# Layer 0 of a two-layer model on one core: the place of the attention's output product, and of VectorE's sum, statistics and normalisations, in the slots of the stream

## What was changed

The output product's two halves are issued behind value products one and two steps later (in one step where the next group is a cross group), always into the second bank, while each group's bank is now given by its place in the batch. VectorE takes the sum a step or two later than before, one tile's statistics per step, the aggregation after that, and normalises one tile per step, ahead of the reciprocals. For the cross attention of the last two batches the statistics of the second tile, the aggregation and the two normalisations keep closer together. The helper `at` gives what is due in a step. All arithmetic stays the same.

```diff
@@ -353,14 +353,38 @@
         units, events = 0, 0
         for i, (kind, b, g) in enumerate(self.groups):
             before = self.groups[i - 1] if i > 0 else None
-            if before is not None and before[0] == "self" and before[2] == 3:
-                self.output_at[i] = (before[1], units, events)
+            output = before is not None and before[0] == "self" and before[2] == 3
+            if output:
+                self.output_at[i] = (before[1], units, events + 1)
                 units += 1
-                events += 1
             self.unit.append(units)
             self.event.append(events)
             units += self.closes(i)
-            events += 1
+            events += 1 + output
+
+        self.taken, self.measured, self.combined, self.applied = {}, {}, {}, {}
+        for i, (b, unit, event) in self.output_at.items():
+            first = 2 * i + self.LAG
+            taken, measured, combined = ((first + 5, (first + 7, first + 8), first + 9) if b < 3
+                                         else (first + 4, (first + 5, first + 5), first + 5))
+            self.taken[i] = taken
+            self.combined[0, b] = combined
+            for n in range(2):
+                self.measured[2 * b + n, unit] = measured[n]
+                self.applied[0, 2 * b + n] = combined + 2 + n
+        for i, (kind, b, g) in enumerate(self.groups):
+            if kind == "cross":
+                stored = 2 * i + self.LAG + 4
+                last = b >= 2 and g == 1
+                self.measured[2 * b + g, self.unit[i]] = stored if last else stored + 2 - g
+                if g == 1:
+                    self.combined[1, b] = stored if last else stored + 1
+                    for n in range(2):
+                        self.applied[1, 2 * b + n] = self.combined[1, b] + 2 + (0 if last else n)
+
+    def at(self, of, step):
+
+        return [key for key, when in of.items() if when == step]
 
     def closes(self, i):
         kind, b, g = self.groups[i]
@@ -372,6 +396,14 @@
 
     def kind(self, t):
         return self.groups[t // 2][0]
+
+    def bank(self, i):
+        kind, b, g = self.groups[i]
+        return g if kind == "cross" else g // 2
+
+    def bank_is_free(self, i):
+
+        return self.unit[i] - (2 if self.bank(i) == 0 and i in self.output_at else 1)
 
     def width(self, t):
         return 3 * P if self.kind(t) == "self" else 4 * P
@@ -484,7 +516,7 @@
                 if kt == 0:
                     pe.wait_ge(s["copied_a"], 2 * i + 2)
                     pe.wait_ge(s["copied_v"], 2 * i + 2)
-                    need(pe, s["stored"], plan.unit[i] - 1)
+                    need(pe, s["stored"], plan.bank_is_free(i))
                     if kind == "cross" and i == 0:
                         pe.wait_ge(loads["ctxT"], 16)
                 for n in range(4):
@@ -496,23 +528,24 @@
                     else:
                         v, at = CT[:, b, kt, g * P + n * 32:g * P + (n + 1) * 32], 0
                         p = PT[:, i % 2, n, kt * S:(kt + 1) * S]
-                    last = nc.tensor.matmul(psO[rows, plan.unit[i] % 2, at:S], v, p,
+                    last = nc.tensor.matmul(psO[rows, plan.bank(i), at:S], v, p,
                                             start=(kt == 0 and plan.opens(i)), stop=(kt == 1 and plan.closes(i)),
                                             skip_group_check=True)
                 if kt == 1:
                     last.then_inc(s["mixed"], 1)
 
-            def output(i):
+            def output(i, t):
                 b, unit, event = plan.output_at[i]
-                if b == 0:
-                    pe.wait_ge(loads["wo0"], 16)
-                pe.wait_ge(s["stored"], unit)
-                for t in range(2):
-                    for j in range(2):
-                        last = nc.tensor.matmul(psO[:, unit % 2, t * D:(t + 1) * D],
-                                                AT[:, 2 * b + j, t * P:(t + 1) * P], WO0[:, j, :],
-                                                start=(j == 0), stop=(j == 1))
-                last.then_inc(s["mixed"], 1)
+                if t == 0:
+                    if b == 0:
+                        pe.wait_ge(loads["wo0"], 16)
+                    pe.wait_ge(s["stored"], unit)
+                for j in range(2):
+                    last = nc.tensor.matmul(psO[:, 1, t * D:(t + 1) * D],
+                                            AT[:, 2 * b + j, t * P:(t + 1) * P], WO0[:, j, :],
+                                            start=(j == 0), stop=(j == 1))
+                if t == 1:
+                    last.then_inc(s["mixed"], 1)
 
             def x_turn(p):
                 pe.wait_ge(s["cross_x"], 2 * p + 2)
@@ -606,9 +639,10 @@
                     turn(t - LT)
                 m = t - LT - 2
                 if 0 <= m < slots:
-                    if m % 2 == 0 and m // 2 in plan.output_at:
-                        output(m // 2)
                     mix(m)
+                    for t_out, at in ((0, m - 1), (1, m - 1 if plan.kind(m) == "cross" else m - 2)):
+                        if at % 2 == 0 and at // 2 in plan.output_at:
+                            output(at // 2, t_out)
                 if t == slots - 1:
                     x_turn(0)
                     x_turn(1)
@@ -684,42 +718,37 @@
                 unit = plan.unit[i]
                 dve.wait_ge(s["mixed"], plan.event[i] + 1)
                 if kind == "self":
-                    nc.vector.tensor_copy(AT[:, 2 * b + g // 2, :], psO[:, unit % 2, 0:S]).then_inc(s["stored"], 1)
+                    nc.vector.tensor_copy(AT[:, 2 * b + g // 2, :], psO[:, plan.bank(i), 0:S]).then_inc(s["stored"], 1)
                 else:
                     if b == 0 and g == 0:
                         dve.wait_ge(loads["gamma"], 16)
                     last = nc.vector.scalar_tensor_tensor(
-                        out=R[:, 2 * b + g, :], in0=psO[:, unit % 2, 0:S], scalar=GM[:, 0:1], in1=X[:, 2 * b + g, :],
-                        op0=ALU.mult, op1=ALU.add)
+                        out=R[:, 2 * b + g, :], in0=psO[:, plan.bank(i), 0:S], scalar=GM[:, 0:1],
+                        in1=X[:, 2 * b + g, :], op0=ALU.mult, op1=ALU.add)
                     last.then_inc(s["stored"], 1)
-                    if g == 1:
-                        dve.wait_ge(s["stored"], unit + 1)
-                        measure(1, b)
 
             def take(i):
                 b, unit, event = plan.output_at[i]
                 if b == 0:
                     dve.wait_ge(loads["x"], 16)
                 dve.wait_ge(s["mixed"], event + 1)
-                nc.vector.tensor_tensor(R[:, 2 * b:2 * b + 2, :], psO[:, unit % 2, :].rearrange("p (t d) -> p t d", t=2),
+                nc.vector.tensor_tensor(R[:, 2 * b:2 * b + 2, :], psO[:, 1, :].rearrange("p (t d) -> p t d", t=2),
                                         X[:, 2 * b:2 * b + 2, :], ALU.add).then_inc(s["stored"], 1)
-                dve.wait_ge(s["stored"], unit + 1)
-                measure(0, b)
-
-            def measure(which, b):
-                for t in (2 * b, 2 * b + 1):
-                    last = nc.vector.bn_stats(stats[:, t, :], R[:, t, :])
-                link(last)
+
+            def measure(t, after):
+                dve.wait_ge(s["stored"], after + 1)
+                link(nc.vector.bn_stats(stats[:, t, :], R[:, t, :]))
+
+            def combine(which, b):
                 for t in (2 * b, 2 * b + 1):
                     last = nc.vector.bn_aggr(mv[:, which, t, :], stats[:, t, :])
                 last.then_inc(s["has_var"], 1)
                 roots.append((which, b))
 
-            def apply(which, b):
-                dve.wait_ge(s["has_rstd"], roots.index((which, b)) + 1)
-                for t in (2 * b, 2 * b + 1):
-                    nc.vector.tensor_scalar(X[:, t, :], R[:, t, :], mv[:, which, t, 0:1], rstd[:, which, t:t + 1],
-                                            ALU.subtract, ALU.mult).then_inc(s["cross_x" if which else "self_x"], 1)
+            def apply(which, t):
+                dve.wait_ge(s["has_rstd"], roots.index((which, t // 2)) + 1)
+                nc.vector.tensor_scalar(X[:, t, :], R[:, t, :], mv[:, which, t, 0:1], rstd[:, which, t:t + 1],
+                                        ALU.subtract, ALU.mult).then_inc(s["cross_x" if which else "self_x"], 1)
 
             def quantise1(p):
                 on = slice(2 * p, 2 * p + 2)
@@ -772,28 +801,30 @@
                 dve.wait_ge(ln.has_std, n + 1)
                 chain(nc.vector.reciprocal(ln.rstd[:, tiles], ln.std[:, tiles]))
 
-            due = {}
             for t in range(steps):
                 if t < slots and plan.kind(t) == "cross":
                     peak(t)
+                for which, tile in plan.at(plan.applied, t):
+                    apply(which, tile)
                 if 0 <= t - 1 < slots:
                     invert(t - 1)
                 if t < slots and plan.kind(t) == "self":
                     peak(t)
```

(25 more changed lines are left out.)

## What the kernel has to compute

```python
x = _layernorm(x + _L0_attn_ref(x, Wq, Wk, Wv, Wo))          # causal self attention, 16 heads, output product Wo
x = _layernorm(x + _L0_xattn_ref(x, ctx_2048, ctx_2048, gamma))   # cross attention, 8 heads, gamma * ret
x = _layernorm(x + _L0_ffn_ref(x, w_up, w_down))             # ternary weights, Hadamard rotations
x = _layernorm(x + _L1_attn_ref(...))                        # layer 1, as before and after the change
x = _layernorm(x + _L1_xattn_ref(...))
x = _layernorm(x + _L1_ffn_ref(...))
```

## Baseline

| | |
|---|---|
| median of 3 runs | 812.45 us (810.34 to 812.76) |
| the profiled execution | 810.87 us, its span 809.1 us |
| TensorE busy | 719.5 us, 89% of the span |
| VectorE busy | 585.2 us, 72% |
| ScalarE busy | 462.9 us, 57% |
| GpSimd busy | 394.9 us, 49% |

### Profiler output for the unedited kernel

How to read it: one execution, slowest core, us unless ns; L and a number is a source line. 1 busy time by engine, 2 the same in 40 slices (tenths; PEclk the granted TensorE clock), 3 DMA queues, 4 the chain that set the end, 5 groups by cost and what they waited for, 6 DMA issues and landing times. The chain is left out here.

```text
span 809.1 us, 19661 instructions
## 1 busy us (share of the span) xinstructions
PE 719.5 (89%) x6512; PEld 469.1 (58%) x6512; DVE 585.2 (72%) x2061; ACT 462.9 (57%) x1488; POOL 394.9 (49%) x344
## 2 busy tenths in 40 slices
PE   6999898998779999999999999998895689999944
PEld 3766666666665444455556555787674545555523
DVE  2756877697796777799999998342346567778756
ACT  2378777675422100399999997100334377888844
POOL 4445654564002566677777776000730146777620
PEclk9999999999998999999999999999996589999987
DMA  9600000000001667610000000430368524454445
GB/s 319 223 2 2 1 2 1 2 1 1 1 1 31 168 154 189 168 37 2 2 2 2 2 2 2 190 149 21 107 251 217 155 80 140 142 159 144 142 123 180
DMA packets 41202, 71.13 MB, mean 88 GB/s; under 512 B 7872, under 2 KB 30028, under 8 KB 40240
## 3 DMA queue, kind: packets, MB, share of 16 engines
q1 hardware_dynamic: 29664, 49.27, 19.3%
q0 software_dynamic: 4896, 11.95, 5.0%
q10 hardware_dynamic: 6544, 8.67, 4.0%
HBM read 41.01 MB, written 9.84 MB: 63 GB/s over the span
## 5 line engine op out<-in xcount | busy, mean ns | idle before, releaser
L1432 ACT ACTIVATE a_room<-a_room,a_nm 128x257 f32<-128x257 f32 x256 | 126.9, 499 | 74.3 <-DVE a_nm L1269 74.1
L1473 POOL TENSOR_TENSOR a_room<-a_room,a_rd 128x1024 f32<-128x1024 f32 x64 | 121.1, 1893 | 46.7 <-DVE a_rd L1277 46.7
L1269 DVE CUSTOM_DVE_ANT_0 a_room<-a_ps,table,NSK 128x256 f32<-128x256 f32 x256 | 111.2, 472 | 0.8 <-PE a_ps L1125 0.8
L838 ACT ACTIVATE l_Pr<-l_Sm,l_nm 128x128 f32<-128x128 f32 (+1 forms) x192 | 88.3, 461 | 32.9 <-DVE l_nm L658 18.9
L924 POOL TENSOR_TENSOR l_Pr<-l_Pr,l_rd 128x256 f32<-128x256 f32 (+1 forms) x80 | 81.9, 1041 | 46.8 <-DVE l_rd L672 46.6
L1125 PEld LDWEIGHTS a_ps<-room 64*128 64x128 f32 x512 | 44.1, 186 | 53.2 <-DVE a_nm L1269 45.6
L1125 PE MATMUL a_ps<-room 64*128 64x256 f32 x512 | 72.3, 402 | 0.6 <-DVE a_nm L1269 0.5
L1247 DVE SCALAR_TENSOR_TENSOR a_room<-a_ps,BQK,table 128x512 f32<-128x512 f32 x80 | 56.4, 746 | 19.1 <-PE a_ps L1206 19.1
L1206 PE MATMUL a_ps<-a_room,W 128*128 128x512 f32 x160 | 69.7, 593 | 0.0
L1153 PE MATMUL a_psO<-a_room,room 128*64 128x512 f32 x256 | 68.8, 617 | 0.0
L2020 POOL DMA_INDIRECT pairs<-ex_y,ti_index x40 | 47.0, 1174 | 31.7 <-ACT ex_y L2167 22.1
(11 more groups left out here) (332 smaller groups left out, 1729.2 us busy)
## 6 DMA issues: line engine op xcount, KB each, us to landing
CT<-room SPq DMA_DIRECT2D x80, 96.0 KB
room<-a_room SPq DMA_DIRECT2D x96, 64.0 KB, 2.1
room<-a_room ACTq DMA_DIRECT2D x96, 64.0 KB, 2.1
room<-in_w_in SPq DMA_DIRECT2D x1, 6144.0 KB, 18.2
room<-in_c_in SPq DMA_DIRECT2D x1, 4096.0 KB, 15.4
room<-pairs SPq DMA_DIRECT2D x8, 512.0 KB, 7.5
W<-in_w SPq DMA_DIRECT2D x1, 3072.0 KB, 12.4
room<-in_w_out SPq DMA_DIRECT2D x1, 3072.0 KB, 20.2
```

The source lines that it names most:

```text
L838: nc.scalar.activation(Pr[:, t % 4, n, 0:n_keys], Sm[:, t % 2, n, 0:n_keys], ACT.Exp, bias=nm[:, t % 2, n:n + 1], scale=-1.0, accum_out=de ...
L1269: nc.vector.tensor_tensor_reduce(out=Sm[:, t % 2, n, 0:S], in0=psS(t)[:, n // 2, n % 2, :], in1=c["window"][:, n % 2, :], scale=-1.0, scal ...
L1432: nc.scalar.activation(Pr[:, t % 4, n, :], Sm[:, t % 2, n, :], ACT.Exp, bias=nm[:, t % 2, n:n + 1], scale=-1.0, accum_out=den[:, t % 2, n: ...
L1473: pool.tensor_tensor(p, p, rd[:, t % 2, :].unsqueeze(2).to_broadcast([P, 4, S]), ALU.mult).then_inc(normed, 1)
```

## A guess before measuring

TensorE was taken to set the pace in the steady slots of layer 0's stream; 9.0 + 1.7 - 0.5 = 10.2 us saved gave 802 us, between 796 and 808 in 8 of 10 cases.

## On the chip

New time over old: 0.9911, so faster.

The kernel takes 804.9 us after the change (median of 4 runs, 804.07 to 806.25) against 812.0 us before (median of 4 in the same comparison). The ratio is 0.9911, with a 95% interval of 0.989 to 0.9933: faster by about 7.1 us. The profiled execution took 804.07 us.

What follows compares the result with a forecast made beforehand.

Steps and rivals of the forecast that it cites:

- the sum's three terms: Layer 0's stream: 9.0 us saved at four output products, 1.7 us saved in cross slots, 0.5 us lost at the end.
- The term of 2.25 us for each product: TensorE's waits at each output product, 1.07 + 0.56 + 0.62 us, would go: 9.0 us for four.
- The cross term of 1.7 us: Cross slots: three normalisation pairs ahead of the reciprocal give back at most 3.3 us of TensorE's idle time; half counted.
- The loss at the stream's end: Batch 1's normalisation falls a slot or two later and TensorE's last steps wait for it: 0.5 us lost, an estimate.
- The way to a slower kernel: Sixteen normalisations ahead of the reciprocal still take 1.14 us each, all reaching TensorE: 18.2 us against 10.2, 820 us; slower 0.03.

## Review

### Why the prediction was right, and where it missed

The forecast was 802 us, 10.2 us less than before; 804.9 us were measured, 7.1 us less. The direction and the main cause were right. Of the sum's three terms the largest was too large, one had another reason than given and one was too small, and what TensorE's clock did behind the stream was not in the sum.

**The main cause: TensorE's gaps around the four output products.** In the steady slots of layer 0's stream TensorE is busy all the time. Before the change the first output product came with three waits of TensorE: 1.07 us for VectorE's copy of the attention's last rows, 0.56 us for the next maxima and 0.62 us for GpSimd's product, the last two because VectorE did its sum, statistics and aggregation in one step (the lump). After the change TensorE's idle time in the eight slots around the first product is 0.42 us instead of 2.29, and the slots take 22.61 us instead of 24.20. With the product put back ahead of the value products the wait of 0.98 to 1.11 us was back at all four, the two waits behind the lump stayed away, and the kernel took 809.19 us, 0.43% less than before; with the product moved but VectorE's work in one step it took 814.28 us, 0.35% more. With the cross attention's normalisation put back as before it took 803.28 us, no more than with the whole change: the stream lost 1.3 of its 8.5 us, but the feedforward behind it took 1.7 us less. So some 7.3 us of the stream's gain come from the surroundings of the four output products, and the whole of it needs both parts: the spread alone gave 4.6 us of the 8.5, the product's place the other 3.9, and only with VectorE's work spread.

**The term of 2.25 us for each product was too large.** The forecast read the waits of the first product, 1.07, 0.56 and 0.62 us, and took them for all four. On the trace before the change they are 2.16 us together at the second product and 1.95 at the third. At the fourth there is no wait for the maxima: 1.11 us go for the copy and 0.93 for GpSimd's product. The three self stretches gained 1.59, 1.84 and 1.71 us. For the fourth product the run with the cross normalisation as before gives 2.14 us (31.85 to 29.71). That makes 7.3 us instead of the forecast 9.0. Two more things were left out. The first three products, each in two halves, hold TensorE for 2.12 us instead of 1.89, and 0.42 us of idle time stay in the first stretch and 0.62 in the second. The 2.14 us are not the product's alone: batch 3's pair of self normalisations behind it, 2.28 us on VectorE before, was two of 0.41 us in that run as well, and no run separates the two.

**That gaps simply add up did not hold.** The sum took the wait for the copy and the waits behind the lump as three separate gains. With the lump left in place the product's move gained 0.64 us in one undisturbed stretch and lost 0.20 in another, and behind the lump's waits of 0.70 and 0.62 us the granted clock fell to 0.50, so that six matmuls took 1.48 us instead of 0.83.

**The cross term of 1.7 us came out near in size, for another reason than given.** It was to come from three pairs of normalisations, placed ahead of the reciprocal, while GpSimd has little to do. With the cross attention's normalisation put back as before, the eight slots from the fourth product on lost 1.64 us; that is one of the three pairs with its statistics, as batch 3's pair of the self attention stayed split in that run, and the third pair lies at the last slots. And the place is not the reason: with the normalisations placed behind the maxima, still one in a step, the kernel took 804.36 us, the same, and a single one took 0.38 us in the cross slots. What shortens them is that a step has one of them instead of two. In the kernel before, the two of a pair and GpSimd's product beside them, each by itself, VectorE's two first:

```profile
162.66 0.38 DVE L721 TENSOR_SCALAR X<-l_R,l_mv,l_rstd 128x256 f32<-128x256 f32 x1
162.96 1.98 DVE L721 TENSOR_SCALAR X<-l_R,l_mv,l_rstd 128x256 f32<-128x256 f32 x1
```

```profile
162.82 1.97 POOL L924 TENSOR_TENSOR l_Pr<-l_Pr,l_rd 128x1024 f32<-128x1024 f32 x1 [0.54 <-DVE l_rd L672]
```

The first starts ahead of GpSimd's product and takes 0.38 us; the second starts behind it and ends only when it has ended, after 1.98 us. With GpSimd idle a pair took 0.73 us. So the 1.14 us for each, which the forecast used, is the mean of a short and a long one. The Trainium skill, page "SBUF — State Buffer", section "SBUF: two separate sides", says that VectorE in its two-port modes and GpSimd take turns at a shared pair of ports for whole instructions, so that the later one waits; the trace agrees, with 1.98 us for the one that started behind the product.

**The loss at the stream's end, put at 0.5 us, was 0.74 us.** The last slots take 8.70 us instead of 7.96. There batch 1's second normalisation is drawn out to 1.54 us ahead of the last reciprocal, and the transposes at the end wait 1.08 us for it. VectorE's and TensorE's lines after the change:

```profile
183.16 1.54 DVE L750 TENSOR_SCALAR X<-l_R,l_mv,l_rstd 128x256 f32<-128x256 f32 x1
```

```profile
184.76 0.66 PE L555 MATMUL l_psS<-table,X 128*128 128x128 f32 x4 [1.08 <-DVE X L750]
```

With the normalisations behind the maxima these slots took 7.43 us.

**Not foreseen: TensorE's clock took 1.7 us back.** The stream gained 8.5 us, but behind it, in the feedforward, TensorE was granted half its clock (0.50, that is 1.2 GHz) after a gap of 2.23 us; a rotation took 3.16 us instead of 1.99 and the product behind it 1.60 instead of 1.04. Before the change the same gap, 2.25 us, left the clock at 1.00. Four idle matmuls in the gap kept it there (41.6 us for the feedforward instead of 43.3), but the kernel then took 808.96 us. The granted clock was lower at the start of layer 1 (0.72 instead of 0.91) and in the first expert tiles (0.67 instead of 0.81), where 1.5 and 1.3 us more went; what took the rest stays open. The Trainium skill, page "TensorE: Matmul & The Clock Gate", section "What's actually happening", says that the clock has two states, set by how busy TensorE has been, and that the watch on it does not begin anew with a kernel, so that the moment of a switch shifts from run to run. The trace agrees with the two states, and in two gaps of the same length only one ended in a fall; the runs show no more of the rule.

**The way to a slower kernel did not come about.** It had the sixteen normalisations, ahead of the reciprocal, still take 1.14 us each and all reach TensorE, 820 us. They take 0.41 us in nearly all slots, and where they took as much as 0.84 us, behind the maxima, TensorE hid them.

The balance of the profiles, in us: 8.52 gained in the stream, 0.37 lost as it starts later, 1.69 lost in the feedforward, 1.40 gained between the start of layer 1 and the end of the first expert tiles (1.27 of it in those tiles, at a clock of 0.81 instead of 0.68), 1.07 lost in what lies behind them: 6.79. What causes that last 1.07 us stays open.

### What to carry to other kernels

Where one engine is busy without a pause, look on its timeline for the few brackets with a releaser, and add them up as an upper bound, each occurrence by its own brackets and not all by the first: what replaces them (a product in two halves) and what stays has to be taken off, here about a fifth in all. Two changes that fill neighbouring gaps of the same engine are not priced one by one; here one of them alone gained nothing. A mean over merged instructions can hide a short and a long one, so a narrower window is worth a look. And behind a stage that becomes shorter TensorE's clock may fall at other spots, which won or lost 1 to 2 us each here, as much as a whole term of the sum.

### What the runs showed of the hardware

The granted clock fell to 0.50 after waits of only 0.70 and 0.62 us (TensorE was busy for 0.38, 0.54 and 0.84 us of the three microseconds from 88 to 91), and in another kernel it stayed at 1.00 across a gap of 2.25 us. Holding it at one place with idle matmuls removed 1.7 us there, and the kernel as a whole became 4 us slower. The length of one gap alone did not tell whether the clock falls.

Of two normalisations in a row beside GpSimd's product of 1.97 us, the one that started ahead of the product took 0.38 us and the one that started behind it 1.98 us.
